# P*V of a cross-attention in four groups of three key tiles a batch instead of six groups of two

### What is the reference?

```python
q_r = jnp.einsum('bshq,hqr->bhsr', q_big, W_qr)
k_r = jnp.einsum('bld,hdr->bhlr', kv_rope, W_kr)
scores = jnp.einsum('bhsr,bhlr->bhsl', q_r, k_r)
attn = jax.nn.softmax(scores, axis=-1)
ctx_c = jnp.einsum('bhsl,bld->bhsd', attn, kv_rope)
ctx_lat = jnp.einsum('bhsd,hkd->bshk', ctx_c, w_kc_kv)
out = ctx_lat.reshape(b, s, H * K) @ Wo.T
```

### Which lines change?

P*V is done in groups of three key tiles: tiles 0 to 2 at step 7, 3 to 5 at step 13, 6 to 8 at step 19 and 9 to 11 at step 1 of the next batch. The row sums of the batch before move from step 5 to behind the group of step 7, and lose a wait on `kt_ready` in front of them; ScalarE saves them at step 8 instead of 6. VectorE's reciprocals move from step 11 to 13, and the context from 21 to 22.

```diff
@@ ScalarE
-                    if k == 6 and not first(n, c):
+                    if k == 8 and not first(n, c):
                         save_sums(n, c - 1)
@@ VectorE
-                    if k == 11 and not first(n, c):
+                    if k == 13 and not first(n, c):
                         reciprocals(n, c - 1)
                     if k in low_at(c):
                         w_low(n, c, low_at(c).index(k))
-                    if k == 21 and not first(n, c):
+                    if k == 22 and not first(n, c):
                         context(n, c - 1)
@@ TensorE
                     if k == 1 and not first(n, c):
-                        pv(n, c - 1, KT_N - 2)
-                        pv(n, c - 1, KT_N - 1)
-                    if k % 4 == 1 and k >= 5:
-                        pv(n, c, t - 2)
-                        pv(n, c, t - 1)
-                    if k == 5 and not first(n, c):
-                        if has_next(n, c):
-                            pe.wait_ge(kt_ready, 2 * (b + 2))
+                        for t in range(KT_N - 3, KT_N):
+                            pv(n, c - 1, t)
+                    if k % 6 == 1 and k >= 7:
+                        for t in range((k - 7) // 2, (k - 7) // 2 + 3):
+                            pv(n, c, t)
+                    if k == 7 and not first(n, c):
                         row_sums(n, c - 1)
@@ TensorE, behind the last batch
-            pv(0, 7, KT_N - 2)
-            pv(0, 7, KT_N - 1)
+            for t in range(KT_N - 3, KT_N):
+                pv(0, 7, t)
```

### What does the profiler show before the change?

How to read it: one execution, slowest core, us unless ns; L and a number is a source line. 1 busy time by engine, 2 the same in 40 slices (tenths; PEclk the granted TensorE clock), 3 DMA queues, 4 the chain that set the end, 5 groups by cost and what they waited for, 6 DMA issues and landing times.

```text
span 360.1 us, 6569 instructions
## 1 busy us (share of the span) xinstructions
PE 336.1 (93%) x2092; PEld 199.0 (55%) x2092; DVE 265.7 (74%) x468; ACT 191.5 (53%) x376; POOL 192.4 (53%) x160
## 2 busy tenths in 40 slices
PE   4978999999999989999999999989999998999995
PEld 4955644334335434454434445434336467999995
DVE  0375884599699699678979966988993578564864
ACT  1235555557557466564755854556756542445331
POOL 9200959754985888687498597744454520000000
PEclk9899999999999999999999999999999999999999
DMA  7998519960434507507234341640731600000100
GB/s 196 208 305 296 176 55 216 222 123 21 132 13 15 153 7 23 154 1 24 52 103 16 21 141 6 23 144 8 23 92 4 24 0 3 0 2 2 28 0 25
DMA packets 16298, 27.52 MB, mean 76 GB/s; under 512 B 5126, under 2 KB 11718, under 8 KB 16144
## 3 DMA queue, kind: packets, MB, share of 16 engines
q1 hardware_dynamic: 16272, 27.19, 40.5%
HBM read 17.99 MB, written 0.46 MB: 51 GB/s over the span
## 4 chain that ended last, share of the span: by engine, by line
PE 70%; DVE 17%; issue 5%; DMA 4%; ACT 2%; SPq 1%; DVEq 0%; POOL 0%; ACTq 0%; POOLq 0%
PE bank L1105 18%; PE bank L1235 9%; PE bank L1206 8%; DVE mx_part L731 8%; PE bank L1080 7%; PE bank L1236 7%; PE bank L1220 5%; PE bank L1124 4%; DVE G L757 3%; DMA G<-in_w_exp 2%; PE bank L1046 2%; DMA G<-in_wkr 2%; PE bank L980 1%; PE bank L1114 1%; PE bank L1068 1%
## 5 line engine op out<-in xcount | busy, mean ns | idle before, releaser
L419 POOL TENSOR_TENSOR G<-G 125x448 f32<-125x448 f32 x96 | 121.3, 1287 | 67.1 <-ACT G L614 67.1
L614 ACT ACTIVATE G<-bank 125x448 f32<-125x448 f32 x192 | 100.3, 544 | 79.5 <-PE bank L1236 77.4
L731 DVE TENSOR_REDUCE mx_part<-bank 128x1 f32<-128x500 f32 x168 | 105.5, 669 | 35.7 <-PE bank L1080 35.6
L1105 PE MATMUL bank<-G,V 125*64 125x448 f32 x384 | 82.8, 552 | 0.0
L1235 PE MATMUL bank<-Q_hi,K_both 128*125 128x448 f16 (+1 forms) x192 | 70.7, 368 | 1.7 <-ACT Q_lo L474 1.1
L1236 PE MATMUL bank<-Q_lo,K_hi 128*125 128x448 f16 (+1 forms) x192 | 67.7, 352 | 0.0
L1080 PE MATMUL bank<-K_both,Q_hi 128*128 128x500 f16 x168 | 59.7, 377 | 8.2 <-DVE mx_part L731 7.9
L757 DVE TENSOR_TENSOR G<-G 125x448 f32<-125x448 f32 x64 | 59.4, 949 | 4.7 <-ACT G L614 4.7
L1235 PEld LDWEIGHTS bank<-Q_hi,K_both 128*125 128x125 f16 x192 | 26.0, 135 | 39.1 <-issue 22.8
L1105 PEld LDWEIGHTS bank<-G,V 125*64 125x64 f32 x384 | 23.2, 136 | 35.3 <-issue 21.0
L1206 PE MATMUL bank<-kv,W 128*128 128x224 f16 x384 | 39.3, 259 | 0.0
(11 more groups left out here) (118 smaller groups left out, 354.8 us busy)
## 6 DMA issues: line engine op xcount, KB each, us to landing
G<-in_w_exp SPq DMA_DIRECT2D x8, 768.0 KB, 5.8
V<-roped SPq DMA_DIRECT2D x8, 336.0 KB
W<-in_wq SPq DMA_DIRECT2D x4, 512.0 KB, 14.8
W<-in_wo SPq DMA_DIRECT2D x1, 2048.0 KB, 8.8
kv<-in_ctx SPq DMA_DIRECT2D x1, 1680.0 KB
recip<-recip_row SPq DMA_DIRECT2D x14, 112.0 KB, 7.9
W<-in_kcq SPq DMA_DIRECT2D x2, 768.0 KB, 12.3
K_hi<-K_both SPq DMA_DIRECT2D x8, 187.5 KB, 5.9
```

The source lines that it names most:

```text
L419: nc.gpsimd.tensor_tensor(to, a, Pr[:, (2 * t + j) % RING, :], ALU.add).then_inc(pool_added, 1)
L614: nc.scalar.activation(Pr[:, k % RING, :], ST[k % 3][0:KP, 0:HALF], ACT.Exp, scale=1.0 / QS)\
L731: nc.vector.tensor_reduce(mx_part[:, r, q:q + 1], MX[(c + i) % 2][:, 0:MXC], X_AXIS, ALU.max).then_inc(mx_read, 1)
L1105: last = nc.tensor.matmul(PV[64 * j:64 * j + 64, 0:HALF], V[c % 2][:, t, :], Pr[:, (2 * t + j) % RING, :], start=(t == 0), stop=(t == KT_N ...
```

### How long did it take before?

| | |
|---|---|
| median of 3 runs | 360.84 us (358.91 to 362.11) |
| the profiled execution's own time | 362.45 us |
| its span | 360.1 us |
| PE busy | 336.1 us (93%) |
| DVE busy | 265.7 us (74%) |
| ACT busy | 191.5 us (53%) |
| POOL busy | 192.4 us (53%) |
| P*V matmuls (L1105) | 384 records, 82.8 us busy |
| score matmuls (L1235, L1236) | 192 + 192, 70.7 + 67.7 us busy |
| maxima chunks (L1080) / their reductions (L731) | 168, 59.7 us / 168, 105.5 us |
| granted clock, mean | 0.995 |

### What was expected?

TensorE was taken to bound the kernel by a small margin over VectorE. From 360.8 us, 4.8 us were saved and 3.0 us came back, giving 359.0 us, between 355.5 and 363.0.

### What happened to the run time?

Slower: a run takes 3.3% more time than it did.

| | before | after |
|---|---|---|
| median | 360.75 us (6 runs) | 372.78 us (370.44 to 377.25, 6 runs) |
| ratio to before | | 1.0327, 95% interval 1.0288 to 1.0366 |
| span of the profiled execution | 360.1 us | 370.9 us |
| from the end of batch 0 to the end of batch 7 | 203.65 us | 214.70 us |
| VectorE's `context` waits for the wide reciprocals | none | 21.6 us, 7 times |

The change made the kernel 12.0 us (3.3%) slower. One of the six runs after, the one of 377.25 us, had a lower granted clock (0.976) than the others and is left out of the ratio. The row "from the end of batch 0" is the time between the first and the last of VectorE's eight merges of the row sums (L764, 87.43 to 291.08 us before and 85.94 to 300.64 us after); it leaves out the setup, whose length wanders by up to 4 us between kernels that have it in common, and the experts.

The account below looks back on a forecast made before the run.

Parts of the forecast that it names:

- The saving: Two of six P*V groups a batch removed, 0.3 us each for entering and leaving: 0.6 us a batch, 4.8 us over eight.
- the maxima's row: Without the group of step 21 ahead, next scores wait longer for the row's copy: 0.2 to 0.3 us a batch, 2 us.
- the late chain of the row sums: Row sums moved behind the group of step 7: about the same distance to the reciprocals kept, no cost counted.
- The rival that I named: Reductions bunch at steps 13 to 19, step 13's reciprocals wait: 0.5 us lost a batch, 364.5 us; slower by over 1%: 0.22.
- longer groups starving VectorE: Three-tile groups take 0.75 us longer, VectorE has nothing left of its two banks; batches without a projection: 1 us in all.

Follow-up runs that it names:

- the old kernel with halved reductions: The kernel before the change, with its 168 maxima reductions reading 250 instead of 500 columns of each chunk: 351.43 us, ratio 0.9762.

### Why was the prediction wrong?

I had forecast 359.0 us, between 355.5 and 363.0; measured were 372.78 us. Point by point:

- **The saving was sized about right, and it was real.** I had put 0.15 us on entering an f32 group and 0.14 us on leaving it, 0.6 us a batch for two groups fewer. In the changed kernel a group of twelve passes took 2.41 us against 2.25 us for the passes alone, so an entry still cost 0.16 us, and P*V's busy time fell from 82.8 to 79.2 us. Only one exit a batch was saved, not two: the maxima's row, which followed the group of step 21, now has its own 0.33 us exit. That makes about 0.46 us a batch, 3.7 us over eight, against the 4.8 us forecast. In batch 0, where no earlier batch's sums are in flight, the stretch from the first score matmul to the merge shrank from 31.8 to 31.1 us.
- **The maxima's row came out as said**: I had put 0.2 to 0.3 us more a batch on it. TensorE stood 0.29 us behind it where 0.15 us had been, and with the exit of its own that makes about 0.3 us.
- **The step that failed first: the late chain of the row sums was put at nothing, because "the row sums keep about the same distance to the reciprocals".** They do, but that is the near end of the chain; I hadn't checked the far end, from the reciprocals over two transfers to the context. The context's move from step 21 to 22 moves it by nothing, since VectorE has no instruction between the two places; the reciprocals' move from step 11 to 13 puts two reductions and two additions ahead of them, 3.1 us. Before, 13.6 us passed between reciprocals and context (189.74 to 203.35 us) with no wait, and 12.8 to 14.5 us in the other batches. In the changed kernel the two transfers between them took until 12.6 us after the reciprocals (197.34 to 209.96 us), and VectorE reached the context 2.56 us too early. So the slack had been between 0.2 and 1.9 us, less than the move took. VectorE works in order, so the weights' subtraction, the last additions, the merge and the next batch's reductions all stood behind it. The context waited 21.6 us in seven batches, 1.7 to 4.6 us in each, where it had waited for nothing. With the context made independent of the transfers, everything else as changed, the kernel took 365.72 us, and two other ways to shorten the wait gave 366.88 and 367.01 us: this wait is 5 to 6 of the 12 us.
- **The rival that I named pointed beside it.** I had said that the reciprocals would wait for the transfer of the sums, ending at 364.5 us. They waited for nothing; it was the context at the other end, and only moving the reciprocals back to step 11 made them wait for the sums (7.4 us in all), for 366.88 us.
- **The term that was mis-sized: 1 us for longer groups starving VectorE.** With the groups of three alone, the whole chain of the sums at its old steps, the kernel took 367.01 us, 6.9 us (1.9%) over the kernel before. About 2 us of that, by an estimate from the entry and exit times, are the row sums' own f32 group in that kernel; the changed kernel with the context's wait taken out, which has no such group, is 5.7 us over. So the groups of three cost 5 to 7 us after what they save. TensorE's chunks waited 13.8 instead of 7.9 us for reductions. I had counted the length of a group as idle time of VectorE and missed what the old groups did for it. The P*V group of step 9 ran for 1.7 us just while VectorE was in its 0.7 to 1.6 us subtraction for the expert weights, and the group of step 17 while it was in the 1.4 us addition of step 16. Without these groups that work is in the open, the two maxima banks are full, and TensorE stands. In the kernel with the groups of three alone these two stands came to 4.7 and 4.2 us.
- **What the runs settle of that, and what not.** With the subtraction moved to step 20, groups of three took 364.31 us instead of 367.01 us, and the stands behind it were gone: the uncovered subtraction is about 3 us of the loss, with intervals that overlap. The stands behind the addition of step 16 stayed (4.2 us); no run moved that addition, so its share is read from the trace and not shown by a run. Groups of two with the subtraction at step 20 took 363.53 us, nearly the same, but because they lost 3 us by the move: TensorE then stood longer at the start of the next batches (0.45 to 0.77 instead of 0.18 us in four of them, 2.73 instead of 1.27 us in a fifth). So it isn't shown that the grouping costs nothing once the subtraction is out of the way. With halved reductions and the subtraction moved, the three-tile kernel still took 355.40 us, 4.0 us over the old kernel with halved reductions; what those 4.0 us are stays open.
- **A reading error at the start.** I took two windows of 28.44 and 28.46 us of the trace for batch periods. The merges of the row sums give the real ones: 29.16, 29.13, 31.15, 28.80, 31.12, 29.55 and 24.74 us before, and 32.56, 30.49, 31.41, 31.89, 31.42, 32.35 and 24.58 us after. The batches with a projection barely grew (31.15 to 31.41 and 31.12 to 31.42 us); those without one lost 1.4 to 3.4 us each. A table by such marks would have hinted at it before the change: VectorE was busy for 25.7 of 29.1 us in a batch without a projection and for 24.9 of 31.2 us in one with it. That the projection's matmuls give VectorE and the transfers the time they need is likely, but no run shows it.

The cause of the outcome: two fits between engines were broken at once. The wide reciprocals landed 1.7 to 4.6 us after VectorE came to need them (5 to 6 us of the time), and the P*V groups no longer lay over two of VectorE's long instructions (the rest, 5 to 7 us, from which the 3 to 4 us of f32 entries and exits saved are already taken off). The first is shown by three different edits; of the second, a run shows the part of the subtraction, and the part of the addition is read from the traces.

### What carries over to other kernels?

In a schedule by step numbers, count a move in instructions of the engine that makes it: a consumer moved by one step may not move at all, while its producer slips behind four instructions, and what was slack for a transfer of 12 us is then a wait at the head of an in-order queue. Before merging long pieces of work of the busiest engine, list what the second-busiest does beside each of them; a piece that looks like overhead may be the cover of another engine's longest instruction. Undo the parts of a mixed change one at a time: here each half of the change cost by itself. Then look at what the undoing itself brings: the late chain with the old groups took 378.67 us, more than the whole change, but with an f32 group more in each batch and with a lower clock behind three of its stands. And a control that moves an instruction out of the way may set it down in another's: the subtraction's new place cost the old grouping 3 us.

### What did the runs show of the hardware?

The same subtraction of VectorE takes 0.68 us or 1.62 us. From VectorE's and GpSimd's timelines of the kernel before:

```profile
199.82 3.06 POOL L419 TENSOR_TENSOR G<-G 125x448 f32<-125x448 f32 x2
...
201.81 1.62 DVE L774 SCALAR_TENSOR_TENSOR W<-G,W 128x512 f32 x1
203.88 0.68 DVE L774 SCALAR_TENSOR_TENSOR W<-G,W 128x512 f32 x1
```

The slow one began at 201.81 us beside GpSimd's additions, which ended at 202.88 us, the fast one after them, so an instruction that is to be hidden can need more than twice its length. The Trainium skill, "Advanced Engine Details and Errata", section "VectorE Performance Modes", says that VectorE's second SBUF port is shared with GpSimd, and that GpSimd's instructions and those of VectorE that use both of its ports block each other. The trace fits that: the slow subtraction ended 0.55 us after GpSimd's additions. Whether this subtraction uses both ports is not shown, and no run here changed GpSimd's work alone.

A wait can cost more than itself. In the kernel with the old groups and the late chain, a stand of TensorE of 2.98 us was followed by a stretch with a granted clock of 0.63, in which a P*V group took 3.15 instead of 1.72 us, almost the ratio of the two levels, 1.2 and 2.4 GHz. Behind stands of 3.02 and 2.93 us the clock was low as well (0.60 and 0.50), behind one of 3.19 us it stayed at 1.00, so the length of the stand alone doesn't decide it. The waits of up to 1.6 us in the changed kernel's batches left the granted clock at 1.00; at its experts, a stand of 2.39 us, from about 307.5 to 309.86 us, reaches into a stretch of 0.70:

```profile
306.00:308.00 2.00, 1.46 (x16) 1.21 (x13) 1.69 (x2) 0.71 (x2) 0.00 (x0) 1.00 0.00 0
308.00:312.00 4.00, 2.15 (x10) 2.15 (x11) 3.32 (x4) 0.97 (x2) 0.00 (x0) 0.70 0.01 4
...
309.86 2.38 PE L1220 MATMUL bank<-W,kv 128*112 128x256 f16 x10 [2.39 <-DVE recip L794]
```
